# Order of the two halves in seven layer norms, and VectorE for the last batch of an attention

### Which function is being tuned?

```python
def _layernorm(x, axis=-1, eps=1e-05):
    m = jnp.mean(x, axis=axis, keepdims=True)
    v = jnp.var(x, axis=axis, keepdims=True)
    return (x - m) / jnp.sqrt(v + eps)
...
h = h + _L0_attn_ref(_layernorm(h), ...)   # retention, norm n0
h = h + _L0_ffn_ref(_layernorm(h), ...)    # 16 experts, norm n1
h = h + _L1_attn_ref(_layernorm(h), ...)   # Mamba, a norm stage of its own (n2)
h = h + _L1_ffn_ref(_layernorm(h), ...)    # grouped experts, norm n3
h = h + _L2_attn_ref(_layernorm(h), ...)   # int8 attention, norm n4
h = h + _L2_ffn_ref(_layernorm(h), ...)    # codebook experts, norm n5
h = h + _L3_attn_ref(_layernorm(h), ...)   # attention below, norm n6
h = h + _L3_ffn_ref(_layernorm(h), ...)    # switch experts, norm n7
```

```python
dots = jnp.einsum('bhid,bhjd->bhij', q, k) * scale
se = dots.mean(axis=1, keepdims=True)
dots = jnp.where(diag, neg_inf, dots)
_, idx = jax.lax.top_k(dots, int(n * 0.75))
dots = jnp.where(keep, dots, neg_inf) + se       # keep: the entries at idx
attn = jax.nn.softmax(dots, axis=-1)
out = jnp.einsum('bhij,bhjd->bhid', attn, v)
return out.reshape(b, n, h * dh) @ w_out + b_out
```

### Which lines change?

In the norm stage VectorE now does scales and rows of the first half right after its statistics, then the same for the second half. ScalarE takes the first root, makes the rows of the first two groups, empties the first group's transposes, takes the second root, empties the second group's and makes the rows of the last two groups. In the attention's last batch the mean and the bar are applied by two VectorE instructions in place of four of GpSimd, and one VectorE multiplication replaces twelve normalising activations of ScalarE. The other fifteen batches are as before.

```diff
             for k in range(2):
                 spread(k)
-            for k in range(2):
                 scales(k)
                 if affine is not None and k == 0:
                     v.wait_ge(w_in, 32)
...
-            for k in range(2):
-                root(k)
-            rows(0)
+            root(0)
+            for g in range(NG // 2):
+                rows(g)
             for g in range(NG):
-                if g + 1 < NG:
-                    rows(g + 1)
                 keep_cols(g)
+                if g == 0:
+                    root(1)
+                if g == NG // 2 - 1:
+                    for j in range(NG // 2, NG):
+                        rows(j)
                 if router is not None and g:
                     keep_logits(g - 1)
...
             pool.wait_ge(bo_added, 1)
-            for b in range(NB):
+            for b in range(NB - 1):
                 logits(b)
                 bar(b)
                 if b >= 2:
                     add_out(b - 2)
+            add_out(NB - 3)
             add_out(NB - 2)
             add_out(NB - 1)
...
-                if b < NB:
+                if b + 1 < NB:
                     normalise(b)
...
+            def last_logits():
+                b = NB - 1
+                x, cut = probs[b % 2][:], neg[b % NRING][:]
+                v.wait_ge(searched, b + 1)
+                v.wait_ge(pt_ready, b - 1)
+                c.step(nc.vector.tensor_tensor(x, along(se[b % NRING][:], 1, heads), cut, ALU.subtract))
+                c.step(nc.vector.scalar_tensor_tensor(x, cut, BAR, x, ALU.add, ALU.min))
+                nc.vector.tensor_reduce(down[b % 2][:], x, AX.X, ALU.max, negate=True).then_inc(lifted, 1)
+
+            def last_normalise():
+                b = NB - 1
+                x = probs[b % 2][:]
+                v.wait_ge(parted, b + 1)
+                nc.vector.tensor_tensor(x, x, along(part[b % 2][:], 2, heads), ALU.mult).then_inc(probs_ready, 1)
...
-            highest(NB - 1)
+            last_logits()
             invert(NB - 1)
+            last_normalise()
```

### What did one profiled run look like?

How to read it: one execution, slowest core, us unless ns; L and a number is a source line. 1 busy time by engine, 2 the same in 40 slices (tenths; PEclk the granted TensorE clock), 3 DMA queues, 4 the chain that set the end, 5 groups by cost and what they waited for, 6 DMA issues and landing times. The chain is left out here.

```text
span 3256.2 us, 39009 instructions
## 1 busy us (share of the span) xinstructions
PE 2358.5 (72%) x12582; PEld 1428.7 (44%) x12622; DVE 2285.9 (70%) x5872; ACT 1592.5 (49%) x2954; POOL 1047.8 (32%) x578
## 2 busy tenths in 40 slices
PE   5879985789888876899821112878889787774467
PEld 4646662334334334599621111422222466664345
DVE  5743344898989996211379998788888699998531
ACT  3232114666665642111127773777778546654211
POOL 2000003888888983577200000000000033444032
PEclk9979996999999998899955555899999899997578
DMA  2230002222222223311100001334435400000231
GB/s 56 35 122 1 1 21 79 81 102 104 91 91 104 91 90 89 117 40 40 60 0 1 0 1 37 102 129 143 149 119 187 133 1 1 1 1 1 92 119 58
DMA packets 86726, 219.12 MB, mean 67 GB/s; under 512 B 35773, under 2 KB 53403, under 8 KB 76955
## 3 DMA queue, kind: packets, MB, share of 16 engines
q1 hardware_dynamic: 80380, 204.38, 18.6%
q0 software_dynamic: 6144, 12.25, 1.2%
HBM read 199.46 MB, written 25.03 MB: 69 GB/s over the span
## 5 line engine op out<-in xcount | busy, mean ns | idle before, releaser
L2518 DVE TENSOR_TENSOR_SCAN mam_st<-mam_da,mam_st 128x512 f32<-128x512 f32 x384 | 441.1, 1204 | 39.7 <-ACT mam_da L2458 36.0
L2286 POOL TENSOR_TENSOR mam_st<-mam_du,mam_b_rows 128x1536 f32<-128x1536 f32 x128 | 441.6, 3450 | 82.1 <-PE mam_ysum L2356 58.1
L2356 PE MATMUL mam_ysum<-mam_st,held_ident 128*128 128x512 f32 x768 | 363.9, 611 | 0.0
L1905 ACT ACTIVATE codw_hp<-cod_up,cod_b 128x512 f32<-128x512 f32 x512 | 316.8, 704 | 83.5 <-PE cod_up L1765 83.4
L2458 ACT ACTIVATE mam_da<-mam_delta,mamw_decay 128x508 f32<-128x508 f32 x384 | 251.6, 681 | 178.5 <-DVE mam_st L2518 143.4
L2657 POOL TENSOR_TENSOR att_probs<-att_se,att_neg 128x1536 f32<-128x1536 f32 x16 | 55.0, 3440 | 795.9 <-DVE att_neg L2867 795.9
L2356 PEld LDWEIGHTS mam_ysum<-mam_st,held_ident 128*128 128x128 f32 x768 | 150.3, 197 | 153.7 <-issue 150.5
L2867 DVE MATCH_REPLACE8 att_neg<-att_top,att_neg 128x128 f32<-128x128 f32 x768 | 201.2, 276 | 0.0
L702 DVE SCALAR_TENSOR_TENSOR held_h<-x_dn,held_gate,held_h 128x192 f32<-128x192 f32 x256 | 89.1, 411 | 154.5 <-PE x_dn L664 152.8
L2047 DVE TENSOR_TENSOR codw_hp<-codw_hp,cod_gate 128x512 f32<-128x512 f32 x256 | 163.6, 681 | 46.8 <-ACT codw_hp L1905 45.5
L1765 PE MATMUL cod_up<-cod_zr,cod_w1r 96*128 96x512 bf16 x512 | 177.9, 386 | 15.8 <-ACT codw_hp L1905 9.4
(11 more groups left out here) (575 smaller groups left out, 5376.4 us busy)
## 6 DMA issues: line engine op xcount, KB each, us to landing
codw_wide_gates<-gate_scratch SPq DMA_DIRECT2D x128, 512.0 KB, 3.9
mam_b_rows<-b_scratch SPq DMA_DIRECT2D x32, 1024.0 KB, 6.7
mam_c_rows<-b_scratch SPq DMA_DIRECT2D x32, 1024.0 KB, 4.6
slot_scratch<-in_slot_fresh SPq DMA_DIRECT2D x2, 3860.0 KB
sw_w<-in_L_w SPq DMA_DIRECT2D x1, 6144.0 KB, 18.6
grw_w<-in_L_w SPq DMA_DIRECT2D x1, 5376.0 KB, 42.8
grw_w<-in_L_w SPq DMA_DIRECT2D x1, 4608.0 KB
sw_w<-in_L_w SPq DMA_DIRECT2D x1, 4608.0 KB, 33.9
```

What stands on the lines that cost most here:

```text
L1905: nc.scalar.activation(hp[step % HOLD][:, j, :], up[u % BANKS][:], ACT.Gelu_apprx_tanh, bias=b1[:, sub * HT + f:sub * HT + f + 1]).then_in ...
L2286: nc.gpsimd.tensor_tensor(st[it % N_ST][:], du[r % 2][:], along(b_rows[:, p % RING, n % PIECE, :], 1, [P, MC, MT]), ALU.mult)\
L2356: last = nc.tensor.matmul(ysum[:, c, :], m.ident[:], st[it % N_ST][:, c, :], start=False, stop=(it % DS == DS - 1))
L2518: nc.vector.tensor_tensor_scan(fs, fa, fs, 0.0, ALU.mult, ALU.add).then_inc(scanned, 1)
```

### How fast was the old version?

| | before |
|---|---|
| median of 3 runs | 3259.4 us |
| lowest and highest | 3259.19 and 3260.62 us |
| profiled execution | 3258.02 us, span 3256.2 us |
| mean granted clock of TensorE | 0.866 of full speed |
| TensorE busy | 2358.5 us (72%) |
| VectorE busy | 2285.9 us (70%) |
| ScalarE busy | 1592.5 us (49%) |
| GpSimd busy | 1047.8 us (32%) |

### What happened to the run time?

The edit hardly moved the run time (-0.48%).

The changed kernel takes 3243.3 us (median of five runs, 3236.3 to 3251.3) against 3259.2 us for the kernel before (now the median of five runs, 3258.2 to 3260.6): the ratio is 0.9952, with a 95% interval of 0.9939 to 0.9966, so 15.9 us are gained. The profiled execution took 3240.5 us, with a span of 3238.7 us against 3256.2 us: 17.5 us less.

A forecast was written before the change was run, and what follows sets the result against it. Barriers put every norm and the attention's end on the path that sets the time, with TensorE the bound in routed norms once begun. Gains of 10.5, 3 and 5.2 us sum to 18.7 us, giving 3241 us, range 3235 to 3248 us.

The forecast's parts named there:

- Routed norms, 3 times 3.5 us: In n1, n3 and n7, TensorE, the bound once begun, starts 3.7 us sooner; 3.5 us counted in each, 10.5 us together.
- Norms without a router, 1 us in each of three: In n0, n4 and n6 only ScalarE's order gains, 1.9 us at best; 1 us taken in each, 3 us together.
- the one with VectorE's tail: Norm n5, without a router, whose tail is VectorE's: nothing was forecast to be gained there.
- the forecast's caution: Norms without a router: less than 1.9 us if TensorE, pausing between the halves, is granted a lower clock.
- The attention's last batch, 5.2 us: End of the attention: exponents starting 3.3 us sooner and normalising 1.9 us shorter, together 5.2 us.
- the shorter mask: Attention's last batch: 10.1 us becomes 3.5 us, but batch 14's emptying on ScalarE limits the gain to 3.3 us, not 6.6.
- Moving the normalising to VectorE: Attention's last batch: normalising goes from 3.6 to 1.75 us, a gain of 1.9 us.
- The way to end slower that was named: Pauses between norm halves leave TensorE at its lower clock into the following stages, costing more than reordering brings: 3267 us.

### Why was the prediction right, and which of its terms were off?

The kernel was forecast at 3241 us, from 3235 to 3248 us, and took 3243.3 us, and 3240.95 us when measured again. The main cause is the one named: in the three norms with a router TensorE starts 3.6 to 3.7 us sooner. In the last of them it began its transposes 6.44 us into the stage in place of 10.16 us, and the three saved 3.56, 3.69 and 3.71 us. With the changed order in these three norms alone the kernel took 3253.04 us against 3258.75 us, and the three saved 11.1 us in its trace. The second part is the attention's last batch, which saved 6.66 us; alone it brought the kernel to 3252.93 us against 3258.91 us. That the total came out so close is partly luck: of the terms below two were too low and one too high, and what the untouched stages took back was put at nothing.

**Routed norms, 3 times 3.5 us: right, a little low.** The reason given was that TensorE has no pause once it has begun. The trace after shows it: the third group's transposes follow the first group's routing without a wait. From its first transpose to the end of its routing TensorE needed 20.3 us in the last of these norms, at a granted clock of 0.50, both before and after: the start moved and the work behind it did not. VectorE's order alone does not do it: with ScalarE's order put back, ScalarE waited 6.32 us for the second statistics before it made any row, TensorE began 11.26 us into the stage, and the seven norms together took 1.2 us longer than before. ScalarE's new order without VectorE's was not run.

**Norms without a router, 1 us in each of three: mis-sized.** They gave 0.90, 0.33 and 0.57 us, 1.8 us and not 3 us, and the one with VectorE's tail lost 0.1 us. VectorE's rows of the second half came no sooner, as forecast: in the second of the three they were ready 13.2 us into the stage, against 13.1 us before. ScalarE's share was ready 2.1 us sooner, and TensorE began the second half's transposes 1.2 us sooner. That is the step that was sized too high, and the clock took part of it back, as the forecast's caution said: from there to the end of its transposes TensorE needed 3.62 us at a granted clock of 0.50 in that norm, against 2.79 us at 0.71 before. In the first norm it waited 2.92 us between the halves, and its last sixteen transposes took 3.05 us, where each eight had taken 1.05 us.

**The attention's last batch, 5.2 us: the mechanism right, the size 1.5 us short.** The forecast was that the shorter mask, two VectorE passes of 1.76 us for four of GpSimd with 10.1 us, would not count in full, since ScalarE had first to empty the results of batch 14, the one before the last. So it was: the maximum was ready at 2997.39 us and the exponents began at 2999.25 us. Moving the normalising to VectorE gave 1.85 us, by the run that left it on ScalarE. What the sum left out was TensorE's clock in the exposed end: before, batch 14's mixing took 2.83 us and the last transposes 2.82 us, and in each of four traces with the full attention change one of the two took 1.53 us. That is 1.3 us. With the mask alone on VectorE both pieces, and the last mixing too, were slow, and the end gained only 2.1 us. The rows show what TensorE did ahead of the last transposes: they took 1.53 us in the two traces in which it had stood idle for 2.5 us, and 2.82 us in the six in which it had stood idle for 4.4 us or more, among them all four with the normalising on ScalarE. So the shorter normalising may itself have a part in the 1.3 us; no run isolates this.

The page TensorE: Matmul & The Clock Gate of the Trainium skill (What's actually happening) says that the array runs at either 1.2 or 2.4 GHz and at nothing between. The trace agrees: the same twelve transposes take 2.82 us where the granted clock is 0.50 of full speed, and 1.53 us where it is 1.00.

**What the forecast left out: the untouched stages.** It let the saved time reach the end in full. The touched stages saved 19.3 us, a little more than the 18.7 us forecast; 17.5 us arrived in the profiled execution and 15.9 us by the medians. The Mamba stage, whose code is the same in every kernel, took from 791.6 to 795.7 us over eight traces, and three kernels with the same code up to the attention began it at 2578.6, 2580.3 and 2583.3 us. In four of the eight traces 1.7 us of that is one projection of 24 matmuls, 5.82 us in place of 4.14 us; in the first trace after it is all of the loss, and one of the four is a kernel whose norms are those of before. Where the other 1.9 to 2.4 us of the longest three lie was not settled. The kernel before itself ran from 3253.5 to 3264.0 us in 21 runs, so one trace against one trace has an error of several microseconds in code that nobody touched, and a forecast's range should hold that.

The way to end slower that was named, TensorE left at its lower clock into the stages behind the norms, happened in a small way: the retention's first twelve matmuls took 2.90 us in place of 1.58 us. But they took 2.90 us too with unchanged norms and the attention alone changed, and 1.57 us when the whole change was measured again, so this was the luck of the first trace and no cost of the change.

### What carries over to other kernels?

Where a stage makes its input in halves, find the engine that is bound from its first instruction to the stage's end, and make its first input first; the engines that feed it must all be looked at, as one that keeps its old order can hold the start back: here it came at 11.26 us and not at 6.44 us with ScalarE's old order. In a stage where one engine's share of the last input comes no sooner, the same reordering brings little: here 0.3 to 0.9 us. At the end of a pipeline, follow the engine that takes over: a shorter step saves only down to the moment at which the next engine is free. And cut the trace at the barriers before explaining a total, since a stage table tells the saved time from the few microseconds by which untouched stages differ from run to run.

### What did the hardware show beside that?

GpSimd's addition of one batch's row to `h` (128x192) took 0.59 us in all cases but one: in every trace in which it started with VectorE's multiplication of the 128x1536 tile it took 2.21 us. In the timeline after it starts at 3004.25 us and the multiplication runs from 3004.26 to 3006.02 us; it ends at 3006.46 us, 0.44 us behind it. With the normalising left on ScalarE the same addition took 0.59 us. It cost nothing here, as nobody waits for it. The page SBUF — State Buffer of the Trainium skill (SBUF: two separate sides) says that a VectorE instruction with two SBUF inputs and a GpSimd instruction that reads SBUF exclude each other on a shared port pair for the length of the whole instruction. The trace agrees, with 1.76 us of multiplication and 1.62 us of added time.

GpSimd needs 3.43 us for the subtraction of the 128x1536 tile where VectorE needs 1.76 us for the same one. And the piece of TensorE's work that is caught at the lower clock changes from trace to trace in the same code, 1.3 us for twelve transposes or 24 small matmuls and 2 us for a projection (2.22 or 4.21 us); in a stretch where such pieces follow one another through ScalarE, nothing hides them.
